# Splitting the low-rank factors B once on 64 rows, and moving spills ahead of stores

### What is the reference?

```python
# layer 0: x += x @ weight[id].T            (a weight of its own for each batch)
# layer 1: x += x @ W + b + ((x @ A[id]) @ B[id]) * 2.0      A: 1024x16, B: 16x1024
# layer 2: x += x @ W.T + b + (x @ sign(mask[batch])) * coeff[batch]
# layer 3: x += x @ W.T + b + (x @ A[id].T) @ B[id].T        A: 16x1024, B: 1024x16
```

### What was edited?

The factors B of a group come in as plain rows of 16 ranks for four batches, 64 partitions in all (partition 4r + b), for both layers at once. ScalarE writes the high part and VectorE the low part of each layer in one instruction of 64x1024 (rounds 8 and 9 of layer 0, in place of rounds 3 to 6 and 11 to 14). GpSimd writes each part to memory four times, so that the copies stand there as 128 rows of 4 x 1024, and SyncE loads them for layer 1 during that layer's products, and for layer 3 during layer 2, as before. In layer 3 of group 0, GpSimd issues all spills first, then the stores of the results (2,2) and (1,2), then the reloads of both; before, spills, stores and reloads were interleaved.

```diff
-LORA_B_FROM = (3, 11)
+LORA_B_AT = {3: 8, 1: 9}
+COPIES = 4
...
-        kept_b = nc.dram_tensor("kept_b", [P, QUAD * D], F32, kind="Internal").ap()
+        kept_b = [nc.dram_tensor(f"kept_b{n}", [2, COPIES, RANK, QUAD * D], F32, kind="Internal").ap()
+                  for n in range(2)]
...
+        def factors(ap, layer, at):
+            n = 2 * at + (0 if layer == 3 else 1)
+            return ap[0:QUAD * RANK, n * D:(n + 1) * D]
...
+            def load_lora_b(g):          # issued where layer 3's B was loaded
+                if g:
+                    sp.wait_ge(lora_added, 4 * HT * 2 * g)
+                for layer, table in ((3, lb3), (1, lb1)):
+                    rows = rows_of(g, 1 + layer // 2, table.shape[0])
+                    for b in range(QUAD):
+                        sp.dma_start(factors(lora_b_raw, layer, 0)[b:QUAD * RANK:QUAD, :],
+                                     pick(table, rows[b])).then_inc(lora_b_loaded, 16)
+            def reload_lora_b(g, layer, b):
+                if layer == 1:
+                    sp.wait_ge(lora_b_kept, 2 * 2 * COPIES * 16 * (g + 1))
+                else:
+                    sp.wait_ge(lora_added, 4 * HT * (2 * g + 1))
+                sp.dma_start(lora_b[:, b * D:(b + 1) * D].bitcast(F32), kept_b[layer // 2].rearrange(
+                    "h c r n -> (h c r) n")[:, b * D:(b + 1) * D]).then_inc(lora_b_ready, 16)
...
-                    if i == OWN // 2 + OT:
-                        load_lora_b(g, 1, lb1)
                 for i in range(PRODUCTS):
                     load_shared(g, 1, i, w1)
+                    if i == 2:
+                        for b in range(QUAD):
+                            reload_lora_b(g, 1, b)
...
+            def keep_lora_b(g):
+                for n, layer in enumerate((3, 1)):
+                    pool.wait_ge(lora_b_lo, 2 * g + n + 1)
+                    for h in range(2):
+                        for c in range(COPIES):
+                            pool.dma_start(kept_b[layer // 2][h, c, :, :].rearrange("r (b d) -> (r b) d", b=QUAD),
+                                           factors(lora_b, layer, 1 - h).bitcast(F32)).then_inc(lora_b_kept, 16)
...
             for i in range(PRODUCTS):
                 spill(3, i)
-                if i in after:
+                if i == AT["S1", 0]:
                     for n in range(HT):
-                        store(0, after[i], n)
-                if i in (AT["S2", 1], AT["A22", 1]):
-                    c = after[AT["S1", 0] if i == AT["S2", 1] else AT["S4", 1]]
+                        store(0, (1, 1), n)
+                if i == AT["S2", 1]:
                     for n in range(HT):
-                        reload(0, c, n)
-            for n in range(HT):
-                reload(0, (1, 2), n)
+                        reload(0, (1, 1), n)
+            for c in FINISHED[1:3]:
+                for n in range(HT):
+                    store(0, c, n)
+            for c in FINISHED[1:3]:
+                for n in range(HT):
+                    reload(0, c, n)
...
             def lora_b_part(g, layer):                       # ScalarE
+                act_e.wait_ge(lora_b_loaded, 2 * QUAD * 16 * (g + 1))
+                copy(factors(lora_b, layer, 1), factors(lora_b_raw, layer, 0), LORA_SCALE[layer]).then_inc(lora_b_hi, 1)
...
-                        if layer == 1:
-                            pe.wait_ge(lora_b_top, 2 * QUAD * (g + 1))
-                            pe.wait_ge(lora_b_lo, 2 * QUAD * (g + 1))
-                        else:
-                            pe.wait_ge(lora_b_ready, 16 * QUAD * (g + 1))
+                        pe.wait_ge(lora_b_ready, 16 * QUAD * (n + 1))
```

More of the change, by code:

```diff
@@ L232, in build @@
         lora_b_loaded = sem("lora_b_loaded")
-        lora_b_top = sem("lora_b_top")
         lora_b_hi = sem("lora_b_hi")
@@ L332, in load_lora_a @@
                         lora_loaded, 16)
-            def load_lora_b(g, layer, table):
-                rows = rows_of(g, 1 + layer // 2, table.shape[0])
-                if layer == 1:
[L338 to L349, removed]
+            def load_lora_b(g):
[7 more added lines that the diff above has]
+            def reload_lora_b(g, layer, b):
+                if layer == 1:
+                    sp.wait_ge(lora_b_kept, 2 * 2 * COPIES * 16 * (g + 1))
[3 more added lines that the diff above has]
+                    "h c r n -> (h c r) n")[:, b * D:(b + 1) * D]).then_inc(lora_b_ready, 16)
             def load_own(g, i, rows):
@@ L405, in _ @@
                     if i == RAW + 2:
-                        load_lora_b(g, 3, lb3)
+                        load_lora_b(g)
                     if i == OWN // 2 - 4:
                         load_lora_a(g, 1, a1)
-                    if i == OWN // 2 + OT:
-                        load_lora_b(g, 1, lb1)
                 for i in range(PRODUCTS):
                     load_shared(g, 1, i, w1)
+                    if i == 2:
+                        for b in range(QUAD):
+                            reload_lora_b(g, 1, b)
                     if g and i >= RAW - HI:
@@ L421, in _ @@
                     if i % HT == 0 and OT <= i < OT + QUAD * HT:
-                        reload_lora_b(g, (i - OT) // HT)
+                        reload_lora_b(g, 3, (i - OT) // HT)
                 for i in range(PRODUCTS):
@@ L515, in _ @@
             pool.dma_start(kept_diag, aux_slot(0)).then_inc(diag_kept, 16)
-            for b in range(QUAD):
-                keep_lora_b(0, b)
+            keep_lora_b(0)
             for i in range(PRODUCTS):
@@ L524, in _ @@
             masked_weights(0, AUX)
-            after = {AT["S1", 0]: (1, 1), AT["S4", 1]: (2, 2), AT["A22", 1]: (1, 2)}
             for i in range(PRODUCTS):
                 spill(3, i)
-                if i in after:
+                if i == AT["S1", 0]:
                     for n in range(HT):
-                        store(0, after[i], n)
-                if i in (AT["S2", 1], AT["A22", 1]):
-                    c = after[AT["S1", 0] if i == AT["S2", 1] else AT["S4", 1]]
+                        store(0, (1, 1), n)
+                if i == AT["S2", 1]:
                     for n in range(HT):
-                        reload(0, c, n)
-            for n in range(HT):
-                reload(0, (1, 2), n)
+                        reload(0, (1, 1), n)
[5 more added lines that the diff above has]
+                    reload(0, c, n)
             for n in range(HT):
@@ L540, in _ @@
                 reload(0, (2, 1), n)
-            for b in range(QUAD):
-                keep_lora_b(1, b)
+            keep_lora_b(1)
             masked_weights(1, 0)
@@ L653, in lora_a_part, with lora_b_part @@
                      lora_a_raw[:, :].rearrange("p (k r) -> p k r", r=RANK)).then_inc(lora_a_hi, 1)
[L655 to L663, removed]
+            def lora_b_part(g, layer):
+                act_e.wait_ge(lora_b_loaded, 2 * QUAD * 16 * (g + 1))
+                copy(factors(lora_b, layer, 1), factors(lora_b_raw, layer, 0), LORA_SCALE[layer]).then_inc(lora_b_hi, 1)
             def product_hi(g, layer, j):
@@ L667, in product_hi @@
                 act_e.wait_ge(h_summed, n + 1)
-                act_e.wait_ge(lora_b_lo, 2 * QUAD * (g + 1))
                 b = bank_sets(layer)[1]
@@ L697, in own_layer @@
                     if layer == 0:
-                        for l, first in zip((3, 1), LORA_B_FROM):
-                            if first <= t < first + QUAD:
-                                lora_b_part(g, l, t - first)
+                        for l in (3, 1):
+                            if t == LORA_B_AT[l]:
+                                lora_b_part(g, l)
                 if layer == 2:
@@ L968, in lora_a_part, with lora_b_part @@
                    ALU.subtract).then_inc(lora_ready, 1)
[L970 to L973, removed]
+            def lora_b_part(g, layer):
+                dve.wait_ge(lora_b_hi, 2 * g + (1 if layer == 3 else 2))
                 nc.vector.scalar_tensor_tensor(
-                    lora_b[P // 2:P, cols], lora_b_raw[P // 2:P, cols], LORA_SCALE[layer],
-                    lora_h[P // 2:P, :].bitcast(F32), ALU.mult, ALU.subtract).then_inc(lora_b_lo, 1)
+                    factors(lora_b, layer, 0), factors(lora_b_raw, layer, 0), LORA_SCALE[layer],
+                    factors(lora_b, layer, 1).bitcast(F32), ALU.mult, ALU.subtract).then_inc(lora_b_lo, 1)
             def product_lo(g, layer, j):
@@ L1347 @@
         "a3": a3.reshape(-1, RANK, KT, P).transpose(0, 3, 2, 1).reshape(-1, P, KT * RANK),
-        "lb1": np.tile(np.asarray(L1_cond_lora_Bs), (1, P // RANK, 1)),
-        "lb3": np.tile(np.asarray(L3_cond_lora_B_w).transpose(0, 2, 1), (1, P // RANK, 1)),
+        "lb1": np.asarray(L1_cond_lora_Bs),
+        "lb3": np.asarray(L3_cond_lora_B_w).transpose(0, 2, 1),
     }
```

### What did one profiled run look like?

The page is one execution under the profiler, slowest core; times in us unless marked ns, Lnnn a source line. Parts: engine busy times, 40 slices in busy tenths (PEclk is TensorE's granted clock), DMA queues, the critical chain, the costliest instruction groups (busy, mean ns, idle before and its releaser), DMA issues.

```text
span 736.9 us, 12144 instructions
## 1 busy us (share of the span) xinstructions
PE 721.7 (98%) x4800; PEld 666.0 (90%) x4800; DVE 532.6 (72%) x591; ACT 433.2 (59%) x539; POOL 102.0 (14%) x195
## 2 busy tenths in 40 slices
PE   4999999999999999999999999999999999999998
PEld 4999998888999999888899999888889999988886
DVE  5798789957898997993747968482289699748022
ACT  6486667455598986645326957433358699643210
POOL 5000011131021111140530200000001112001010
PEclk9999999999999999999999999999999999999999
DMA  8997788498489879779999996725547888764532
GB/s 304 403 344 247 289 290 341 142 366 307 160 288 368 295 239 356 264 282 404 379 384 397 304 359 197 268 102 207 196 132 258 312 306 283 261 225 167 190 136 107
DMA packets 61067, 200.12 MB, mean 272 GB/s; under 512 B 7746, under 2 KB 14402, under 8 KB 61010
## 3 DMA queue, kind: packets, MB, share of 16 engines
q1 hardware_dynamic: 43090, 134.24, 51.5%
q0 software_dynamic: 17344, 64.58, 23.8%
q10 hardware_dynamic: 576, 0.52, 0.2%
HBM read 156.84 MB, written 42.47 MB: 270 GB/s over the span
## 4 chain that ended last, share of the span: by engine, by line
PE 91%; DVE 4%; DMA 3%; SPq 1%; ACT 0%; issue 0%
PE bank L1154 28%; PE bank L1155 28%; PE bank L1156 28%; PE bank L1220 4%; DMA w_lo_f<-w_dram 2%; PE bank L1227 2%; DVE w_lo L823 2%; DMA w_lo_f<-mask_dram 1%; DVE lora_b L974 1%; DVE act L891 0%; DVE act L903 0%; DVE val L885 0%; SPq L308 0%; SPq L343 0%; ACT w_hi L554 0%
## 5 line engine op out<-in xcount | busy, mean ns | idle before, releaser
L1154 PE MATMUL bank<-act,w_hi 128*128 128x256 f32 (+1 forms) x1472 | 466.3, 317 | 12.0 <-DVE w_lo L1131 10.5
L1155 PE MATMUL bank<-act,w_hi 128*128 128x256 f32 (+1 forms) x1472 | 465.8, 316 | 0.0
L1156 PE MATMUL bank<-act,w_lo 128*128 128x256 f32 (+1 forms) x1472 | 465.3, 316 | 0.0
L1154 PEld LDWEIGHTS bank<-act,w_hi 128*128 128x128 f32 x1472 | 282.0, 192 | 28.8 <-DVE w_lo L1131 10.5
L1156 PEld LDWEIGHTS bank<-act,w_lo 128*128 128x128 f32 x1472 | 281.9, 191 | 17.8
L1155 PEld LDWEIGHTS bank<-act,w_hi 128*128 128x128 f32 x1472 | 282.1, 192 | 16.0
L823 DVE TENSOR_TENSOR w_lo<-w_lo_f,w_hi 128x1024 fp32r<-128x1024 f32 x147 | 179.0, 1219 | 56.4 <-ACT w_hi L554 56.3
L554 ACT ACTIVATE w_hi<-w_lo_f 128x1024 fp32r<-128x1024 f32 (+1 forms) x149 | 155.2, 1044 | 72.8 <-PE bank L1156 21.2
L551 ACT ACTIVATE val<-bank,bias 128x512 f32<-128x512 f32 x96 | 64.1, 681 | 89.8 <-PE bank L1156 89.7
L870 DVE SCALAR_TENSOR_TENSOR w_lo_f<-w_lo_f,coeff_sb,aux 128x1024 f32<-128x1024 f32 x64 | 81.8, 1278 | 29.7 <-ACT w_lo_f L583 28.0
L554 ACT ACTIVATE act<-val 128x512 fp32r<-128x512 f32 (+1 forms) x120 | 71.3, 600 | 51.6 <-DVE val L962 25.0
(11 more groups left out here) (44 smaller groups left out, 307.1 us busy)
## 6 DMA issues: line engine op xcount, KB each, us to landing
w_lo_f<-w_dram SPq DMA_DIRECT2D x91, 512.0 KB, 6.5
w_lo_f<-mask_dram SPq DMA_DIRECT2D x64, 512.0 KB, 4.3
kept_hi<-w_hi POOLq DMA_DIRECT2D x28, 512.0 KB, 6.3
kept_lo<-w_lo POOLq DMA_DIRECT2D x28, 512.0 KB, 7.7
aux<-w_dram POOLq DMA_DIRECT2D x32, 448.0 KB, 4.8
w_lo<-kept_lo SPq DMA_DIRECT2D x28, 512.0 KB, 3.5
w_hi<-kept_hi SPq DMA_DIRECT2D x28, 512.0 KB, 4.4
lora_b_f<-lb_dram SPq DMA_DIRECT2D x16, 512.0 KB, 7.3
```

The costliest lines, as they stand in the source:

```text
L1154: nc.tensor.matmul(dst, lhs_hi, moving_hi, start=start, stop=False, skip_group_check=more)
L1155: nc.tensor.matmul(dst, lhs_hi, moving_lo, start=False, stop=False, skip_group_check=more)
L1156: return nc.tensor.matmul(dst, lhs_lo, moving_hi, start=False, stop=stop, skip_group_check=more)
```

### How fast was the old version?

| what | before |
|---|---|
| median of 3 runs | 738.41 us (738.05 to 739.2) |
| the profiled execution's own time | 738.67 us |
| span of that execution in the profile | 736.9 us |
| PE (TensorE matmul) busy | 721.7 us, 98% |
| DVE (VectorE) busy | 532.6 us, 72% |
| ACT (ScalarE) busy | 433.2 us, 59% |
| POOL (GpSimd) busy | 102.0 us, 14% |
| moved by DMA | 200.12 MB, mean 272 GB/s |

### Faster or slower?

Run time stayed within half a per cent, up by 0.37%.

| what | before | after |
|---|---|---|
| median of 7 runs | 738.41 us (738.05 to 740.73) | 741.75 us (739.30 to 743.85) |
| ratio, 95% interval | | 1.0037 [1.0024, 1.0050] |
| span of the profiled execution | 736.9 us | 742.1 us |
| that execution's own time | 738.67 us | 743.85 us |

The kernel became slower by about 0.4%. The profiled execution after the change is the longest of its seven. Five of the seven have a mean granted TensorE clock of 0.995 to 0.998; the two at 1.000 are the shortest, with 739.30 and 740.84 us.

The account below looks back on a forecast made before the run. TensorE, busy 98% of the span, was taken to bound the kernel. Only the 1.0 us wait was to vanish: 738.4 - 1.0 = 737.4 us, between 736.4 and 739.0; faster by over 0.2% 0.18, within 0.2% 0.71, slower 0.11.

Parts of the forecast that it names:

- The step that failed: Sixteen 256 KB writes per group and layer 1's 2 MB reload start in rounds 8 and 9; B is used 30 us later.
- The rival that the prediction priced: SyncE stands at its wait for all copies, layer 1's weights queued behind; 2 us per group, 741.5 us; slower 0.11.
- The gain that was forecast: Second half's input (L903): four VectorE splits, 4.9 us, leave the chain, B's loads shrink; the 1.0 us wait vanishes.
- The 0.5 us wait near 588 us: In group 1, it follows a mask transfer; reloads of B keep their size there, so it stays.
- the spills ahead of the stores: Moving them ahead works where TensorE shows no wait at all, so nothing of it is on the path.

### Why was the prediction wrong?

Forecast were 737.4 us (736.4 to 739.0) with 0.71 for no change beyond 0.2%; measured were 741.75 us, ratio 1.0037 [1.0024, 1.0050].

- The main cause is the place of a 2 MB burst on SyncE. In group 1, the four reloads of layer 1's B are issued at 454.23 us, just ahead of the first high part of that layer's weights. That transfer then lands 11.0 us after its issue in place of 4.6 us; TensorE needs it 8.1 us after its issue (465.35 - 457.21) and stands for 3.1 us. At the 384 GB/s that the transfers moved from 442 to 460 us, 2 MB take 5.5 us (an estimate), near the 6.4 us by which it landed later. With these reloads alone moved behind the loads of unit 6, the transfer landed after 5.0 us, the wait was gone, and the kernel took 737.25 us, ratio 0.9977 [0.9968, 0.9985]. The two ratios to before differ by 1.0037 / 0.9977 = 1.0060, about 4.4 us for the place alone.
- The wait cost about twice its length. Behind it the granted clock was 0.50 until about 474.5 us; there 14 distances between starts took 6.1 us (468.47 to 474.57) that at full clock take 14 x 0.23 = 3.2 us. So 3.1 us of standing and 2.9 us of half clock make 6.0 us in the profiled execution, the longest of seven; the two of the seven with a mean clock of 1.000 took 739.30 and 740.84 us. With the smaller waits (1.3 us new, 1.0 and 0.5 us gone) that is 5.8 us, where the span grew by 5.2 us.
- The step that failed: the prediction weighed the new writes and the reload against the date at which B itself is needed ("some 30 us or more later"), found room, and gave them no term in its sum. It named the weights that queue behind the reloads only for the case that SyncE stands at its wait, and not for the time that the 2 MB themselves take ahead of them. Weights of the shared layers in group 1 come in as two transfers, and the high part has a ring of only four buffers. A buffer comes free when the unit four before is done, so three units are left until it is needed. At the end of layer 0, with 152 matmuls in 18 us and 24 in a unit, a unit lasts 18 / 152 x 24 = 2.8 us and three last 8.5 us; SyncE is ahead by no more than that. In group 0 TensorE shows no wait behind the same burst (issued from 95 us on): there the high parts are written by ScalarE from weights that come in through the ring of seven buffers.
- The rival that the prediction priced had the nearest time (741.5 us; 737.4 plus 2 us in each group is 741.4) by another mechanism, so that this match is chance: SyncE standing at its wait for all copies, in both groups. The trace shows no standing there, and the loss falls in group 1 alone.
- Full queues are not the cause by themselves. With the late writes kept and the reloads moved, the DMA share was 1.00 from 442 to 460 us and TensorE had no wait there; with group 1's splits and writes of B started 22 us earlier and the reloads left in place, the share was 0.66 and the wait was still 2.0 us (740.23 us, ratio 1.0015 [1.0004, 1.0027]). That the loss was smaller there may be the writes' share; it is not shown, as the intervals overlap. What made the wait is the place in SyncE's order of issue: in the changed kernel the last reload landed at 465.6 us and the high part behind it at 468.2 us. The Trainium skill, page "DMA: Bandwidth & Descriptors", section "Two DMAs through the same engine are not ordered", says that descriptors within one queue of one DMA engine start in the order in which they stand; the landing after 11.0 us with the burst ahead and 5.0 us with it behind agrees.
- The gain that was forecast came: the 1.0 us wait of TensorE for the low part of the second half's input near 62 us is gone after the change. It is gone with the reloads moved too, where TensorE had lost only 0.2 us between its start and that place. Whether the four splits that VectorE no longer does there or the smaller loads of B did it was not separated. The 0.5 us wait near 588 us, forecast to stay, is not seen either; with group 1's splits made earlier a wait of 1.0 us for a low part of a weight stands there (580 to 600 us), so it comes and goes, and no run shows why. With the reloads moved, what the B part alone gives is 0.9977 / 0.9985 = 0.9992, about 0.6 us, if the order of the spills is worth what it measured on its own; the intervals of the two ratios are wider than that. The 737.25 us of that kernel lie beside the forecast 737.4 us, but some 1 us of the gain comes with the order of the spills, which was priced at nothing.
- That the spills ahead of the stores lie off the path was near: this part put alone into the kernel before gave 0.9985 [0.9976, 0.9994], 1 us that no wait in its profile explains. This stays open.
- A wait near 30 us for the split of an early weight was 1.3 us in the changed kernel. A wait in the same stretch, 18 to 36 us, was 1.1 us with group 1's splits made earlier, 0.2 us or less with the reloads moved, 0.4 us in the kernel before with the spill order alone, and not counted in the kernel before. The transfer behind the 1.3 us was issued at 14.65 us, ahead of any load of B, so this looks like scatter of the start; it wasn't tried by itself.

### What carries over to other kernels?

When a transfer is added to an engine's list, ask first for the date of the transfers behind it, and only then for its own: 2 MB ahead of a load with 8 us of room cost 3.1 us of standing, and the same 2 MB behind it cost nothing. A ring's reach is the room that the next load has (here four buffers left three units of 2.8 us), and it is shortest where the units are short. Price a new wait of TensorE with the lower clock that can follow it; in the profiled execution that doubled it.

### What was not expected of the hardware?

A single stop of 3.1 us brought the granted clock from 1.00 to 0.50 and left it there for some 6 us after work had come back; a stop of 2.0 us, with the splits made earlier, also brought it down (0.76 on average from 468 to 475 us), but only after work had come back: the distances between starts were about 0.23 us until 468.0 us and 0.43 us from 468.36 to 471.34 us. The waits of 1.0, 1.3 and 1.7 us in these traces did not. For one 512 KB transfer, a queue with a share of 1.00 could mean 5.0 us or 11.0 us to landing; its place in the issuing engine's order made the difference, as moving the reloads alone showed.
